# A GRU recurrence on eight cores: input transfers in two pieces, range checks spread over other steps, another order of products around the passes

### What does this kernel compute?

```python
def step(h, inp):
    x_t, prop = inp
    comb = jnp.concatenate([x_t, h], axis=-1)
    z = jax.nn.sigmoid(comb @ Wz + bz)
    r = jax.nn.sigmoid(comb @ Wr + br)
    comb2 = jnp.concatenate([x_t, r * h], axis=-1)
    h_cand = jnp.tanh(comb2 @ Wh + bh)
    h_new = (1.0 - z) * h + z * h_cand
    h_next = jnp.where(prop, jnp.tanh(h_new @ Wp + bp), h_new)
    return (h_next, h_new)
...
_, ys = jax.lax.scan(step, h0, (xs, do_prop))
...
x = x + _L0_cond_ref(x, cond_1024, ...)
```

### What does the change do?

- The own input is loaded in two transfers instead of three, and the first weight block in two instead of four; the two alternate.
- The 20 peak reductions run in steps 19 to 30 instead of 15 to 29. Twelve stand between the kept part and the new state of a step, eight behind a step.
- Around a pass, the past columns' Z gate and their update move behind the own pass, and fills move: from step 19 on, in a step before a pass, the fill of R goes behind the candidate, and in the step after a pass the past pass and the fill of Z do.
- Range checks and the matmul that counts for them run in the last step instead of after it. The last own column, which has no seam, is left out of the comparison.
- TensorE gets a branch hint, placed ahead of its last products, for the branch behind the verdict; its rare path is now a body of its own.
- The output leaves in three transfers (4, 3 and 1 steps) instead of two (4 and 4).

```diff
@@ -45,6 +45,7 @@
 QUADS = STEPS // PROP
+STORES = ((0, PROP), (PROP, OWN_LEN - 1), (OWN_LEN - 1, OWN_LEN))
 LAST = STEPS - 1
...
@@ -110,12 +111,14 @@
-PEAK_STEPS = sorted([*range(FULL_FROM, LAST - 1), *(n for n in range(FULL_FROM, LAST - 5) if n % PROP in (1, 2))])
-assert len(PEAK_STEPS) == PEAKS - 1
-SEAMS = COLS
+WAITING_PEAKS = list(range(GATES_FULL_FROM, LAST))
+CLOSING_PEAKS = [n for n in range(GATES_FULL_FROM, LAST - 1) if n % PROP != PROP - 1]
+assert len(WAITING_PEAKS + CLOSING_PEAKS) == PEAKS - 1
 LEASTS = W_PIECES + OWN_PIECES
-CHECKS = KT * SEAMS + PEAKS + LEASTS
+OWN_SEAMS = OWN - 1
+GAPS = KT * (OWN_SEAMS + PASTS)
+CHECKS = GAPS + PEAKS + LEASTS
...
@@ -323,6 +326,10 @@
+        def thin(n):
+            return n < GATES_FULL_FROM
...
@@ -342,19 +349,9 @@
-            def load_first(m):
-                sp.dma_start(staged(0)[:, m], w_in[:, 0, m]).then_inc(w_first_loaded[m], 16)
-            def load_x(i):
-                part, ks = X_PIECES[i]
-                sp.dma_start(x_own[:, part, ks], x_own_in[:, part, ks]).then_inc(x_own_loaded[i], 16)
-            load_first(0)
-            load_x(0)
-            load_x(1)
-            for m in range(1, KT):
-                load_first(m)
-            load_x(2)
+            for part, some in enumerate((slice(0, 1), slice(1, KT))):
+                sp.dma_start(staged(0)[:, some], w_in[:, 0, some]).then_inc(w_first_loaded[part], 16)
+                sp.dma_start(x_own[:, part], x_own_in[:, part]).then_inc(x_own_loaded[part], 16)
             for b in range(1, W_BLOCKS):
...
@@ -364,12 +361,13 @@
-            for q in range(OWN_LEN // PROP):
-                sp.wait_ge(y_ready, min((q + 1) * PROP, OWN_LEN - 1))
-                if q == OWN_LEN // PROP - 1:
+            for t0, t1 in STORES:
+                if t1 < OWN_LEN:
+                    sp.wait_ge(y_ready, t1)
+                else:
                     sp.wait_ge(last_y_ready, 1)
-                sp.dma_start(out[q], y[:, q * PROP:(q + 1) * PROP]).then_inc(y_stored, 16)
-            sp.wait_ge(y_stored, 16 * (OWN_LEN // PROP))
+                sp.dma_start(out[t0 // PROP][:, t0 % PROP:t0 % PROP + t1 - t0], y[:, t0:t1]).then_inc(y_stored, 16)
+            sp.wait_ge(y_stored, 16 * len(STORES))
             again_sp = flagged(sp)
...
@@ -528,19 +525,30 @@
             for n in range(START + 1, STEPS):
-                if after_prop(n):
-                    if n > START + 1:
-                        own_passed(n // PROP - 1)
-                        past_gate(C, past_cand, ACT.Tanh, n - 1)
+                if n == START + 1:
                     gate(R, r_gate, ACT.Sigmoid, n)
-                    keep_past(n, R)
                     seed_next(n, R)
                     gate(Z, z_gate, ACT.Sigmoid, n)
-                    if n > START + 1:
-                        past_passed(n // PROP - 1)
+                    keep_past(n, R)
                     keep_past(n, Z)
                     gate(C, cand, ACT.Tanh, n)
                     seed_next(n, Z)
+                elif after_prop(n):
+                    own_passed(n // PROP - 1)
+                    past_gate(Z, past_z, ACT.Sigmoid, n - 1)
+                    past_gate(C, past_cand, ACT.Tanh, n - 1)
+                    gate(R, r_gate, ACT.Sigmoid, n)
+                    seed_next(n, R)
+                    gate(Z, z_gate, ACT.Sigmoid, n)
+                    if thin(n):
+                        past_passed(n // PROP - 1)
+                    else:
+                        seed_next(n, Z)
+                    gate(C, cand, ACT.Tanh, n)
+                    if thin(n):
+                        seed_next(n, Z)
+                    else:
+                        past_passed(n // PROP - 1)
                 else:
                     gate(R, r_gate, ACT.Sigmoid, n)
...
@@ -552,7 +560,8 @@
                 past_gate(R, past_r, ACT.Sigmoid, n)
-                past_gate(Z, past_z, ACT.Sigmoid, n)
+                if not after_prop(n + 1) or n == LAST:
+                    past_gate(Z, past_z, ACT.Sigmoid, n)
                 if after_prop(n):
...
@@ -614,18 +623,17 @@
-                own, past = slice(0, OWN), slice(OWN, SEAMS)
-                nc.vector.tensor_scalar(most_sq[:, own], ignored[:, own], IGNORED_SQ, (OWN_TOLERANCE * X_SCALE) ** 2, ALU.mult, ALU.add)
-                nc.vector.tensor_scalar(most_sq[:, past], ignored[:, past], IGNORED_SQ, PAST_TOLERANCE ** 2, ALU.mult, ALU.add).then_inc(most_ready, 1)
+                nc.vector.memset(own_most_sq[:], (OWN_TOLERANCE * X_SCALE) ** 2).then_inc(most_ready, 1)
+                nc.vector.tensor_scalar(most_sq[:], ignored, IGNORED_SQ, PAST_TOLERANCE ** 2, ALU.mult, ALU.add).then_inc(most_ready, 1)
...
                 part, ks = X_PIECES[i]
-                dve.wait_ge(x_own_loaded[i], 16)
+                dve.wait_ge(x_own_loaded[part], 16)
                 nc.vector.tensor_scalar(x_hi[:, part, ks], x_own[:, part, ks], X_SCALE, None, ALU.mult).then_inc(x_hi_ready[i], 1)
...
                 part, ks = X_PIECES[i]
-                dve.wait_ge(x_own_loaded[i], 16)
+                dve.wait_ge(x_own_loaded[part], 16)
                 dve.wait_ge(x_hi_ready[i], 1)
...
@@ -637,6 +645,7 @@
                 n = i - W_PIECES
+                dve.wait_ge(past_loaded[n], 16)
                 return past_x[:, n * PAST_FOLD:(n + 1) * PAST_FOLD, :, 0:PAST_BLOCKS], AX.XYZ
...
@@ -671,6 +680,8 @@
                     past_reset(n)
+                if after_prop(n) and not thin(n):
+                    past_pass_state(n)
                 dve.wait_ge(kept_ready, nth(n))
...
@@ -708,14 +719,27 @@
-                    dve.wait_ge(own_start_kept, 3)
+                    dve.wait_ge(own_start_kept, 2)
                 nc.vector.tensor_scalar(carry[:], prop[:], X_SCALE, None, ALU.mult).then_inc(h_ready, 1)
+            def check_ranges():
+                at = GAPS
+                dve.wait_ge(peak_ready, PEAKS)
+                nc.vector.tensor_scalar(checks[:, at:at + PEAKS], peaks[:], PART_MOST, None, ALU.is_le).then_inc(ranges_checked, 1)
+                dve.wait_ge(n_reached_ready, 1)
+                nc.vector.tensor_scalar(checks[:, at + PEAKS:CHECKS], n_reached, 1.0, None, ALU.is_ge).then_inc(ranges_checked, 1)
+                dve.wait_ge(ranges_checked, 2)
+                with nc.allow_low_precision("counts under 2048"):
+                    nc.vector.tensor_reduce(n_passed[:, 2:3], checks[:, at:CHECKS], AX.X, ALU.add).then_inc(passed_ready, 1)
+                dve.wait_ge(past_start_kept, 1)
...
+            def past_after_update(n):
                 if FULL_FROM <= n < LAST:
...
@@ -786,25 +810,30 @@
                         pass_state(n)
+                        past_after_update(n - 1)
                         past_new_state(n - 1)
...
                     keep_state(n)
-                    if n > START + 1:
+                    if n > START + 1 and thin(n):
                         past_pass_state(n)
...
                     keep_state(n)
+                if n in WAITING_PEAKS:
+                    i = WAITING_PEAKS.index(n)
+                    peak(i)
+                if n == LAST:
+                    check_ranges()
                 new_state(n)
...
                     past_reset(n)
+                    if not after_prop(n + 1):
+                        past_after_update(n)
                 else:
                     past_keep(n)
-                for _ in range(PEAK_STEPS.count(n)):
-                    if peaks_sought >= PEAKS - 1 - PAST_PIECES:
-                        dve.wait_ge(past_loaded[peaks_sought - (PEAKS - 1 - PAST_PIECES)], 16)
-                    peak(peaks_sought)
-                    peaks_sought += 1
+                if n in CLOSING_PEAKS:
+                    peak(PEAKS - 2 - CLOSING_PEAKS.index(n))
                 if n == LAST - 1:
...
@@ -814,32 +843,25 @@
-            at = KT * SEAMS
-            dve.wait_ge(peak_ready, PEAKS)
-            nc.vector.tensor_scalar(checks[:, at:at + PEAKS], peaks[:], PART_MOST, None, ALU.is_le).then_inc(ranges_checked, 1)
-            dve.wait_ge(n_reached_ready, 1)
-            nc.vector.tensor_scalar(checks[:, at + PEAKS:CHECKS], n_reached, 1.0, None, ALU.is_ge).then_inc(ranges_checked, 1)
-            dve.wait_ge(ranges_checked, 2)
-            with nc.allow_low_precision("counts under 2048"):
-                nc.vector.tensor_reduce(n_passed[:, 2:3], checks[:, at:CHECKS], AX.X, ALU.add).then_inc(passed_ready, 1)
...
+            dve.wait_ge(own_start_kept, 2)
+            dve.wait_ge(most_ready, 2)
+            own, at = slice(0, OWN_SEAMS), KT * OWN_SEAMS
+            dve.wait_ge(own_done[PR], QUADS)
+            nc.vector.scalar_tensor_tensor(own_gap[:, :, own], prop[:, :, own], X_SCALE, next_own[:, :, own], ALU.mult, ALU.subtract).then_inc(check_step, 1)
+            dve.wait_ge(check_step, 1)
+            nc.vector.tensor_tensor(own_gap_sq[:, :, own], own_gap[:, :, own], own_gap[:, :, own], ALU.mult).then_inc(check_step, 1)
```

(84 more changed lines are left out.)

### What did one profiled run look like?

The page is one execution under the profiler, slowest core; times in us unless marked ns, Lnnn a source line. Parts: engine busy times, 40 slices in busy tenths (PEclk is TensorE's granted clock), DMA queues, the critical chain, the costliest instruction groups (busy, mean ns, idle before and its releaser), DMA issues.

```text
span 238.8 us, 13430 instructions; the slowest of 8 cores (235.9 to 238.8 us)
## 1 busy us (share of the span) xinstructions
PE 215.9 (90%) x6025; PEld 204.9 (86%) x6025; DVE 175.6 (74%) x420; ACT 150.2 (63%) x383; POOL 31.9 (13%) x48
## 2 busy tenths in 40 slices
PE   3499999989989999989879999999999997999970
PEld 1378888989989998989879999999999997999970
DVE  2457697567858787868788877788767898589771
ACT  3384576488868868875875647665566565476630
POOL 0010020022232422220000000000121122022200
PEclk9999999999999999999999999999999999999997
DMA  6999989100000000000000000000000002000011
GB/s 159 259 342 288 308 210 147 23 4 3 5 3 5 3 7 3 4 5 3 5 3 4 5 5 3 5 3 3 7 5 4 5 3 86 13 3 5 4 55 42
DMA packets 3082, 12.25 MB, mean 51 GB/s; under 512 B 464, under 2 KB 592, under 8 KB 2256
## 3 DMA queue, kind: packets, MB, share of 16 engines
q1 hardware_dynamic: 2304, 9.59, 12.5%
q0 software_dynamic: 576, 1.77, 4.6%
q10 hardware_dynamic: 144, 0.01, 0.0%
HBM read 12.07 MB, written 1.06 MB: 55 GB/s over the span
## 4 chain that ended last, share of the span: by engine, by line
PE 79%; DVE 9%; issue 3%; ACT 3%; DMA 3%; SPq 0%; DVEq 0%
PE own_bank L887 35%; PE past_bank L887 26%; PE own_bank L995 5%; PE own_bank L998 5%; PE own_bank L992 5%; PE spare L887 3%; DMA x_own<-x_own_in 3%; DVE peaks L644 2%; DVE h_hi L676 1%; ACT cand L431 1%; DVE taken L670 1%; DVE rh_hi L654 1%; DVE past_kept L725 1%; ACT r_gate L431 1%; DVE checks L840 0%
## 5 line engine op out<-in xcount | busy, mean ns | idle before, releaser
L887 PE MATMUL own_bank<-h_hi,w_store 128*128 128x65 f16 x1312 | 48.6, 193 | 2.8 <-DVE h_hi L705 1.4
L887 PE MATMUL past_bank<-past_x,w_store 128*128 128x64 f16 (+1 forms) x1248 | 49.7, 194 | 1.3 <-issue 1.2
L887 PEld LDWEIGHTS own_bank<-h_hi,w_store 128*128 128x128 f16 x1312 | 43.5, 97 | 3.9 <-issue 3.8
L887 PEld LDWEIGHTS past_bank<-past_x,w_store 128*128 128x128 f16 x1248 | 42.5, 98 | 1.9 <-issue 1.8
L887 PE MATMUL past_bank<-past_h,w_store 128*128 128x64 f16 x896 | 34.7, 194 | 0.0
L476 ACT ACTIVATE own_bank<-x_sums 128x260 f32<-128x260 f32 x84 | 32.3, 391 | 2.9 <-DVE x_sums L596 0.9
L887 PE MATMUL own_bank<-rh_hi,w_store 128*128 128x65 f16 x720 | 26.9, 193 | 4.3 <-DVE rh_hi L654 3.3
L887 PEld LDWEIGHTS past_bank<-past_h,w_store 128*128 128x128 f16 x896 | 30.0, 98 | 0.1
L887 PEld LDWEIGHTS own_bank<-rh_hi,w_store 128*128 128x128 f16 x720 | 23.9, 97 | 5.5 <-issue 5.1
L670 DVE SCALAR_TENSOR_TENSOR taken<-cand,z_gate 128x260 f32<-128x260 f32 x28 | 12.0, 430 | 18.4 <-ACT cand L431 18.4
L431 ACT ACTIVATE cand<-own_bank 128x260 f32<-128x260 f32 x28 | 10.7, 384 | 20.4 <-PE own_bank L887 20.4
(11 more groups left out here) (104 smaller groups left out, 354.5 us busy)
## 6 DMA issues: line engine op xcount, KB each, us to landing
ring<-w_in SPq DMA_DIRECT2D x6, 1024.0 KB, 14.5
past_x<-x_past_in POOLq DMA_DIRECT2D x4, 432.0 KB, 8.2
out<-y SPq DMA_DIRECT2D x2, 520.0 KB, 3.3
ring<-w_in SPq DMA_DIRECT2D x4, 256.0 KB, 8.0
x_own<-x_own_in SPq DMA_DIRECT2D x2, 272.0 KB, 5.2
x_own<-x_own_in SPq DMA_DIRECT2D x1, 544.0 KB, 10.0
marks<-marks_in SPq DMA_DIRECT2D x1, 69.5 KB, 9.9
vecs<-vecs_in ACTq DMA_DIRECT2D x1, 10.0 KB, 3.6
```

Source lines behind the costliest of these rows:

```text
L887: return nc.tensor.matmul(dst, weights, v, start=False, stop=True, skip_group_check=True)
```

### How long did it take before?

| | before |
|---|---|
| median of 3 runs | 240.14 us |
| profiled execution, its own time | 240.59 us |
| its span (slowest core, core 4) | 238.8 us |
| spans of the 8 cores | 235.9 to 238.8 us |
| TensorE busy (matmuls) | 215.9 us, 90% |
| VectorE busy | 175.6 us, 74% |
| ScalarE busy | 150.2 us, 63% |

### What was expected?

The kernel was taken as bound by TensorE, busy 216 of 239 us, with only its idle time to win: 240.1 - 4.1 + 0.8 - 0.5 - 0.2 - 1.8 - 0.3 = 234.0 us, range 231.3 to 237.3.

### Did it help?

Faster: a run takes 1.4% less time than it did.

| | before | after |
|---|---|---|
| time, median (range) | 240.1 us (238.99 to 254.97) | 236.84 us (235.4 to 237.47) |
| ratio, 95% interval | | 0.9861 (0.9824 to 0.9898) |
| profiled execution, its own time | 240.59 us | 237.37 us |
| span of the slowest core (core 4 in both) | 238.8 us | 235.6 us |
| spans of the 8 cores | 235.9 to 238.8 us | 230.0 to 235.6 us |

The account below looks back on a forecast made before the run.

Parts of the forecast that it names:

- faster by over 2%: Whole kernel: the outcome held likeliest, chance 0.73.
- the outcome that was given 0.24: Whole kernel: time within 2% of the kernel before, chance 0.24; slower had 0.03.
- The way named for it: Strongest way to miss 2%: hint does nothing, doubled peaks delay each step by 0.4 us; about 237.5 us.
- Peaks out of steps 15 to 18: Between 113 and 126 us: no peak before step 19, so TensorE's waits on rh_hi go, 2.7 us off.
- The wait for the state behind the pass of step 27: Near 202 us: no peak between step 27's end and the pass behind it, 1.4 us off.
- steps with two peaks: Steps 20 to 22 and 24: two peaks (1.21 + 1.69 us) fill VectorE, 0.8 us added.
- The order around the passes: Seven passes, each with 0.1 to 0.3 us lacking past products to cover the own chain: 0.5 us off in all.
- The final chain: End of the kernel: range checks leave the final chain, 0.2 us off.
- The hint: Closing barrier, SyncE standing 3.5 us for TensorE's sequencer: the hint takes part of it, 1.8 us off.
- The store: End: SyncE waits 2.8 us for the verdict after the store landed, so storing the last result alone gains nothing.
- The input: Start: last half of the first piece, in one transfer issued earlier, may come 0.3 us sooner; 0.3 us off.

### Why the time fell by 3.3 us, and where the forecast of 6.1 us missed

The main cause of the gain is the branch hint. Before, the time from the verdict (the instruction that writes `again`) to the end of the span was 4.54 us on the median core; on core 4 SyncE stood 3.5 us of it at the closing barrier, waiting for TensorE's sequencer. With the change it is 1.51 us. With the hint alone taken out, it was 4.32 to 4.57 us again and the kernel took 240.35 us, no faster than before (0.9985, 0.9953 to 1.0016). In the kernel before, the hint alone gave 238.24 us against 240.61. What the engine waited for is a piece of its program: on all 16 cores without the hint, an instruction transfer of 16,384 bytes starts 1.6 to 2.0 us after the verdict and takes 0.9 to 1.3 us, and the work ends 1.7 to 1.8 us behind it. In the six kernels with the hint no such transfer ends between the verdict and the end of the span, on any of 48 cores. That this queue is TensorE's is inferred: it carries 0.80 MB in the run, and TensorE has 12,050 of the 13,430 instructions. The Trainium skill, "Runtime: NRT & Kernel Launch", section "Instruction fetch mechanics", says that a taken branch to a place outside the fetched window waits for a DMA fetch; the traces agree.

The second cause is the place of the range peaks. VectorE makes rh_hi, the state times the reset gate, which TensorE needs for the candidate. Steps 16 to 19 fell from 28.27 to 25.95 us, since VectorE no longer had peaks of 1.2 us each ahead of it. With the peaks alone put back in steps 15 to 29 these steps took 28.26 us, and the kernel took 238.66 us.

Each taken out alone, the two are worth 3.5 and 1.8 us, more than the whole 3.3 us; if they add, the rest of the change cost time.

The forecast was 234.0 us, range 231.3 to 237.3, with faster by over 2% as the likeliest; measured are 236.84 us and 1.4%. The time lies in the range, but near its upper edge, and the outcome that was given 0.24 came. The way named for it, a hint worth nothing, is not how it came: the hint was worth more than forecast. Step by step:

- Peaks out of steps 15 to 18, 2.7 us off: 2.3 us, about right.
- The wait for the state behind the pass of step 27, 1.4 us off, and 0.8 us on for steps with two peaks, so steps 20 to 31 should have been 0.6 us shorter: this is the step that failed. The wait did fall to 0.2 us. But these steps became 0.8 us longer in the median (92.98 to 93.75 us) and 1.3 us on the slowest core. The wait was replaced by others: in steps with two peaks VectorE has no pause, and the new state of an ordinary step comes late, 1.5 us of waits on the slowest core. The forecast counted four steps with two peaks, those with one of 1.69 us; four more (25, 26, 28 and 29) have two of 1.21 us. With all peaks cut to 8 elements the steps took 91.87 us; with them back in their old place 93.65 us. So the peaks cost 1.8 to 1.9 us there in either place, and moving them gained nothing in these steps.
- The order around the passes, 0.5 us off: it gained in one place and lost in another. Steps 4 to 7 fell from 22.35 to 21.81 us, and steps 4 to 15 together from 64.79 to 64.02 us (64.0 to 64.5 us in all six kernels with the new order, 64.8 in both with the old). But with the peaks in their old place and the new order, steps 20 to 31 took 93.65 us against 92.98 before, 0.7 us more. A new wait of 0.3 to 0.4 us for the past state, behind the moved past pass, is part of it and stayed with small peaks; the rest stays open.
- The final chain, 0.2 us off: 3.29 to 3.20 us, 0.1 us.
- The hint, 1.8 us off: mis-sized, it was 3.0 us, nearly all of the barrier wait.
- The store, worth nothing because SyncE waits 2.8 us for the verdict after it has landed: this misreads the waits. SyncE waits for the verdict first (L332) and for the store behind it (L334). On core 4 before, the store's last packet came 0.4 us ahead of the verdict; on three other cores it came 0.2 to 0.9 us after it, and only the barrier hid that. On core 6 SyncE waited 1.3 us for it, as the lines below show. With the hint alone in the kernel before, the 520 KB transfer ended the span of two cores, 0.6 to 0.7 us late. With 130 KB in the last transfer no core ended later than 1.56 us after the verdict.
- The input, 0.3 us off: wrong in sign. The first piece did land 0.3 us sooner (ScalarE takes it at 8.16 instead of 8.51 us on core 4), but the first tanh came 0.15 us later on the median core and 2.4 us later on the slowest (43.52 to 45.88 us); over all profiles the means are 42.87 us with the old transfers and 43.75 us with the new. The bundled 768 KB of weights lets the second unit of products start late, 12.39 in place of 11.67 us, and on that core TensorE's matmuls kept double length until 18.00 instead of 14.25 us. Putting the old transfers back gave 236.13 against 236.84 us, intervals overlapping.

SyncE's waits on core 6 before (us in total, times, longest):

```profile
SPq L332 <- DVE again L844: 2.8, 1, 2.8
SPq L123 <- PEq L123: 2.4, 1, 2.4
SPq L334 <- DMA out<-y: 1.3, 1, 1.3
```

That the time lies in the range is in part luck: a hint 1.2 us better than forecast stood against steps 20 to 31, 1.4 us worse, and the input. In the profiled executions the median core gained 5.8 us (236.9 to 231.1 us), close to the forecast of 6.1 us, and the slowest 3.2 us. Over more executions (17 of the kernel before, 4 of the changed one) the slowest core fell from 238.8 to 234.8 us and the median core from 237.6 to 232.1 us in the mean, so the distance between them grew from 1.2 to 2.8 us. With the old input transfers put back it was 1.8 us. The forecast read one core and had no term for this spread; that the input transfers made most of it is likely and not shown, as the distance varies between 1.1 and 2.8 us among the kernels with the new ones.

### What carries over to other kernels?

Where a barrier at the end waits for one engine's sequencer behind a large branch body, look for an instruction transfer in that wait and try a branch hint first: it was worth 3.0 us here, and a store may come up right behind it. Work that is moved into an engine's idle time must be summed per step with all that stands there already, not only with the wait that it should leave: here the waits moved with it. On many cores, split the time by a milestone that all of them share: the median and the slowest core can answer to different parts of one change.

### What did the runs show of the hardware that was not expected?

- Without the hint, one instruction transfer of 16,384 bytes (0.9 to 1.3 us) stands between the verdict and the end of the span on all 16 cores of two kernels, and 4.25 to 4.75 us pass there. With the hint it is 1.4 to 1.6 us on all 40 cores of the changed kernel and of the four that differ from it in peaks or input.
- Four matmuls of 272 columns took 0.91 us at the start and 0.46 us later, while the granted clock read 1.00. On core 4 the changeover came at 14.25 us before, in unbroken work since 9.22 us, and at 18.00 us after, in unbroken work since 12.39 us, behind a pause of 0.8 us. The pause is not what sets it: in the same execution after, two cores with pauses of 0.5 and 0.6 us changed over at 11.38 and 11.27 us, and one without a pause at 15.54 us. What does stays open.
- Three small weight loads (256 KB each) let the second unit of products begin at 11.67 us on core 4 and one of 768 KB at 12.39 us, though the same bytes were issued in the same order. Two loads of 272 KB let TensorE's first product of inputs begin at 5.0 to 6.2 us (24 cores), one of 544 KB at 7.0 to 10.2 us (40 cores).
